# Second half-batch's block-0 projections moved into TensorE's prologue gaps, GpSimd scales from unit 1 on, VectorE reordered

**Profiler page.** How to read it: one execution, slowest core, us unless ns; L and a number is a source line. 1 busy time by engine, 2 the same in 40 slices (tenths; PEclk the granted TensorE clock), 3 DMA queues, 4 the chain that set the end, 5 groups by cost and what they waited for, 6 DMA issues and landing times.

```text
span 226.5 us, 10273 instructions
## 1 busy us (share of the span) xinstructions
PE 214.1 (95%) x4334; PEld 184.4 (81%) x4334; DVE 190.7 (84%) x394; ACT 159.3 (70%) x341; POOL 64.5 (28%) x104
## 2 busy tenths in 40 slices
PE   7899999999999999999999899999999999999883
PEld 7759986678889887788878788888888888888673
DVE  6688558689899996899995999999999989999960
ACT  2853136765667777777868688888888888888662
POOL 7958424002005323622272040005003100500241
PEclk9999569999999999999999999999999999999999
DMA  5920000000000000100010001001000100000011
GB/s 159 256 37 4 1 3 0 1 3 3 4 3 3 3 3 3 38 3 1 6 38 4 0 6 38 4 0 35 0 0 0 35 0 0 18 17 0 3 38 38
DMA packets 5392, 4.57 MB, mean 20 GB/s; under 512 B 1969, under 2 KB 5266, under 8 KB 5362
## 3 DMA queue, kind: packets, MB, share of 16 engines
q1 hardware_dynamic: 5248, 4.13, 6.9%
q10 hardware_dynamic: 114, 0.00, 0.0%
HBM read 2.56 MB, written 1.57 MB: 18 GB/s over the span
## 4 chain that ended last, share of the span: by engine, by line
PE 51%; DVE 31%; POOL 6%; issue 6%; ACT 5%; DVEq 0%; POOLq 0%; ACTq 0%
PE banks L1028 8%; PE banks L1013 7%; PE banks L1039 6%; PE banks L1071 6%; PE banks L1056 6%; PE banks L994 5%; PE banks L1005 5%; DVE ssum L1487 3%; PE banks L781 3%; DVE smax L1496 3%; DVE score L1493 3%; DVE ssum L1466 2%; DVE score L1498 2%; PE banks L805 2%; DVE score L1480 2%
## 5 line engine op out<-in xcount | busy, mean ns | idle before, releaser
L510 POOL TENSOR_TENSOR fin_img<-fin,x 96x96 f32<-96x96 f32 (+2 forms) x28 | 20.4, 758 | 79.5 <-ACT fin L701 79.5
L678 ACT ACTIVATE score<-score 128x768 f32<-128x768 f32 x32 | 26.8, 838 | 11.8 <-DVE score L1498 6.1
L684 ACT ACTIVATE prob_t<-banks 128x768 f32<-128x768 f32 x32 | 25.9, 811 | 9.8 <-PE banks L1039 9.7
L1462 DVE TENSOR_TENSOR score<-banks,bias 128x768 f32<-128x768 f32 x24 | 23.0, 957 | 9.4 <-PE banks L1028 8.8
L1071 PEld LDWEIGHTS banks<-o_sb,wout_sb 128*96 128x96 f32 x192 | 24.0, 163 | 8.1 <-issue 4.3
L1028 PE MATMUL banks<-k_sb,q_sb 32*64 32x64 f32 x1536 | 29.7, 221 | 0.7 <-DVE score L1493 0.6
L1028 PEld LDWEIGHTS banks<-k_sb,q_sb 32*64 32x64 f32 x1536 | 25.9, 132 | 5.1 <-issue 2.4
L1013 PE MATMUL banks<-wqkv_sb,xn 128*128 128x384 f32 x64 | 29.2, 538 | 0.4 <-ACT q_sb L659 0.4
L994 PE MATMUL banks<-xn,wqkv_sb 128*128 128x128 f32 x192 | 27.1, 277 | 1.5 <-ACT v_sb L674 1.1
L1039 PE MATMUL banks<-ident,score 128*128 128x128 f32 x192 | 26.3, 273 | 1.7 <-DVE score L1480 1.7
L1005 PE MATMUL banks<-xn,wqkv_sb 128*128 128x128 f32 x192 | 26.7, 275 | 0.0
(11 more groups left out here) (163 smaller groups left out, 340.6 us busy)
## 6 DMA issues: line engine op xcount, KB each, us to landing
out<-fin_img SPq DMA_DIRECT2D x7, 192.0 KB, 2.1
x_sb<-in_x SPq DMA_DIRECT2D x4, 192.0 KB, 3.7
x_sb<-in_x SPq DMA_DIRECT2D x2, 384.0 KB, 6.5
wqkv_sb<-in_L_conv_w_qkv SPq DMA_DIRECT2D x1, 432.0 KB, 6.4
bias<-in_L_conv_pos_emb SPq DMA_DIRECT2D x16, 2.0 KB
w_sb<-in_L_conv_W SPq DMA_DIRECT2D x1, 180.0 KB
wout_sb<-in_L_conv_w_out SPq DMA_DIRECT2D x1, 144.0 KB, 7.0
interp_sb<-in_interp SPq DMA_DIRECT2D x1, 128.0 KB, 6.6
```

Source lines behind the costliest of these rows:

```text
L678: a.activation(score[:, u[1], :, :], score[:, u[1], :, :], ACT.Exp).then_inc(s_ex, 1)
L684: a.activation(prob_t[:, u[1] % 2, :, :, :, :].rearrange("p h t b c -> p (h t b c)").rearrange("p (x c) -> p x c", x=2), home[:, :, 0:HALF ...
```

**Starting point.**

| what | value |
|---|---|
| median time of 3 runs | 227.01 us |
| the profiled execution: its time, its span | 228.33 us, 226.5 us |
| busy TensorE / VectorE / ScalarE / GpSimd | 214.1 / 190.7 / 159.3 / 64.5 us |
| VectorE busy in 20 to 30, 30 to 40, 40 to 50 us | 6.14, 7.39, 7.47 us of 10 |
| VectorE busy in 50 to 110 us | 55.5 us of 60 |
| TensorE busy in 150 to 170 us | 20.00 us of 20, 491 matmuls |
| VectorE's sums of units 0 and 4 begin | 50.87 us, 76.05 us |

**Reference program.**

```python
def _L0_conv_ref(x, W1, b1, W2, b2, sim_alpha, sim_beta):      # clustering block, 4 heads of 24
    y = jnp.einsum('bchw,cd->bdhw', x, W1) + b1[None, :, None, None]
    # y -> p (points) and two (k, v) streams, per head
    for i in range(NMOD):
        k, v = (r[i, 0], r[i, 1])
        kc = _pool(k, CL, CL).reshape(b, HD, M_PER).transpose(0, 2, 1)
        vc = _pool(v, CL, CL).reshape(b, HD, M_PER).transpose(0, 2, 1)
        ka = _pool(k, AG, AG).reshape(b, HD, AG * AG)
        va = _pool(v, AG, AG).reshape(b, HD, AG * AG).transpose(0, 2, 1)
        # similarity -(distance), one-hot (i == 0) or softmax weights, weighted sums of va
        aggs.append(_cluster_agg(ka, kc, va, vc, hard=i == 0))
    agg = jnp.concatenate(aggs, axis=1)
    pa = _pool(p, AG, AG).reshape(b, HD, AG * AG)
    sim = sim_alpha[None, :, None] * _cosine(agg, pa) + sim_beta[None, :, None]
    assign = jax.nn.softmax(sim, axis=1)
    out = jnp.einsum('bmc,bmn->bcn', agg, assign).reshape(b, HD, AG, AG)
    out = jax.image.resize(out, (b, HD, H, W), method='bilinear')
    return jnp.einsum('bchw,co->bohw', out, W2) + b2[None, :, None, None]

def _L1_conv_ref(x, w_qkv, w_out, b_out, pos_emb):             # shifted 8x8 windows, 12 heads of 32
    qkv = xs @ w_qkv
    dots = jnp.einsum('bhwid,bhwjd->bhwij', q, k) * SCALE
    dots = dots + pos_emb[REL[..., 0], REL[..., 1]]            # and the two window masks
    attn = jax.nn.softmax(dots, axis=-1)
    out = jnp.einsum('bhwij,bhwjd->bhwid', attn, v)
    out = out @ w_out + b_out

x = x + _L0_conv_ref(_gn(x), ...)      # _gn: group norm over 3 channels x 256 pixels
x = x + _L1_conv_ref(_gn(x), ...)
```

**Patch.** TensorE makes the keys, points, values, point norms and similarities of half 1 in the prologue, from the normalised pooled images, instead of between the first attention units. Values of half 1 get banks 4 and 5 and are both moved by ScalarE, which also normalises all 8 pooled images of half 1. The pad of `wqkv_sb` and `xn` is set later on GpSimd. Some statistics go through other banks. GpSimd scales the probabilities of units 1 to 11 instead of 4 to 11. VectorE's stream is put in another order. The number of `keep_warm` matmuls after the first 32 goes from 23 to 20, at other places. Cut to its core:

```diff
-GPSIMD_SCALES = range(4, 12)
+GPSIMD_SCALES = range(1, 12)
-        values_in = [[bank[4], bank[5]], [left[1], right[1]]]
+        values_in = [[bank[4], bank[5]]] * 2
-        means_in = [[bank[0], bank[6]], [bank[4], bank[4], bank[6]]]
-        vars_in = [[bank[1], bank[6]], [bank[5], bank[7][:, 256:], bank[7]]]
-        by_vector = [5, 2]
+        means_in = [[bank[0], bank[6]], [bank[7][:, 256:], bank[7][:, 320:], bank[6]]]
+        vars_in = [[bank[1], bank[6]], [bank[7][:, 256:], bank[7][:, 320:], bank[7]]]
+        by_vector = 5
...
@@ GpSimd @@
+            inverse_root(0, 1)
+            root_points(0)
+            root_norms(0)
+            pool.wait_ge(e_norms_root, 1)
             chain(g_.memset(wqkv_sb[C:128, :], 0.0))
             g_.memset(xn[C:128, :, :, :], 0.0).then_inc(s_padded, 1)
             pool.wait_ge(s_padded, 1)
-            root_points(0)
-            root_norms(0)
-            inverse_root(0, 1)
...
@@ ScalarE @@
             run((root_vars, normalise_pooled, move_clusters, move_keys0, move_keys1, move_points, square_points,
-                 soft_exps, move_values, move_last_values, move_features, assign_exps), 0)
-            normalise_pooled(1, left_out=1)
+                 soft_exps, move_values, move_last_values), 0)
+            residual(2)
+            normalise_pooled(1)
+            move_features(0)
+            run((move_keys0, move_clusters), 1)
+            assign_exps(0)
+            run((move_values, move_keys1), 1)
             move_up(0)
-            normalise_pooled(1, done=PI - by_vector[1] - 1)
-            residual(2)
-            run((move_keys0, move_clusters), 1)
+            run((move_points, square_points), 1)
             residual(3)
+            move_last_values(1)
...
-                    run((move_keys1, move_points, square_points), 1)
...
-            within = {1: (soft_exps, move_values), 4: (move_features,),
+            within = {1: (soft_exps,), 4: (move_features,), 5: (assign_exps,), 6: (move_up,)}
...
@@ TensorE @@
             keep_warm(11)
-            run((project_clusters, project_keys0, project_keys1, project_points, similarities, project_values_left,
-                 project_values_right, point_norms), 0)
+            run((project_clusters, project_keys0, project_keys1), 0)
+            group_means(0, 1)
+            run((project_points, similarities), 0)
+            group_vars(0, 1)
+            run((project_values_left, project_values_right, point_norms), 0)
+            keep_warm(2)
             run((hard_sums, soft_sums), 0)
-            group_means(0, 1)
-            keep_warm(4)
+            keep_warm(6)
             run((cluster_norms, point_products, project_features), 0)
-            group_vars(0, 1)
+            keep_warm(3)
+            project_keys0(1)
             keep_warm(3)
             spread_norms(0)
-            keep_warm(10)
+            run((project_clusters, project_values_left, project_keys1), 1)
             upsample(0)
-            keep_warm(2)
+            project_points(1)
             mix_features(0, (0, 1))
-            project_keys0(1)
-            keep_warm(2)
+            point_norms(1)
+            similarities(1)
             group_means(1, 0)
-            project_clusters(1)
+            keep_warm(2, bank[5])
             group_vars(1, 0)
             mix_features(0, (2, 3))
-            keep_warm(2, bank[4])
+            keep_warm(4, bank[5])
+            project_values_right(1)
             project_q((0, 0))
             project_k((0, 0), True)
             project_v((0, 0))
-            project_keys1(1)
 
             pe.wait_ge(e_x1, PP)
             scores((0, 0))
-            project_points(1)
             project_q((0, 1))
+            group_means(1, 1)
             project_k((0, 1), True)
             project_v((0, 1))
             scores((0, 1))
-            group_means(1, 1)
             project_q((0, 2))
+            group_vars(1, 1)
             project_k((0, 2), True)
             project_v((0, 2))
-            similarities(1)
-            group_vars(1, 1)
             scores((0, 2))
...
@@ VectorE @@
             aggregate(0, 0)
+            x_stats(8, 10)
             center(0, 0)
-            run((invert_std, pooled_scales, normalise_pooled), 0)
-            x_stats(8, 12)
-            cluster_keys(0)
-            x_stats(12, 16)
-            run((hard_weights, soft_weights, move_point_norms), 0)
+            x_stats(10, 11)
+            invert_std(0)
+            pooled_scales(0)
+            x_stats(11, 14)
+            run((normalise_clusters, normalise_pooled), 0)
+            x_stats(14, 16)
             aggregate(0, 1)
+            run((cluster_keys, square_keys), 0)
+            center(0, 1)
+            hard_weights(0)
+            variance(0, 1)
+            run((soft_weights, move_point_norms), 0)
+            pooled_scales(1)
             cluster_features(0)
...
+            window_bias()
+            move_norms(0)
+            normalise_clusters(1)
+            run((point_cosines, invert_norms, cosines), 0)
+            cluster_keys(1)
             assignment(0)
-            normalise_pooled(1)
+            square_keys(1)
             move_up(0)
-            window_bias()
...
-            cluster_keys(1)
...
+            second = {0: (hard_weights,), 1: (soft_weights,), 2: (cluster_features,),
...
-            for n in range(LEAD * WINDOWS):
+            run(second[0], 1)
+            for n in range(1, LEAD * WINDOWS):
                 if n in GPSIMD_SCALES:
-                    soften_with_gpsimd(n)
+                    inverse_sums(n)
+                    add_bias(n + 1)
+                    maxima(n + 1)
+                    subtract(n + 1)
                 else:
```

More of the change, by code:

```diff
@@ L489, in _ @@
             pool.wait_ge(s_padded, 1)
-            root_points(0)
-            root_norms(0)
-            inverse_root(0, 1)
             window_masks()
             inverse_root(1, 0)
+            root_points(1)
             inverse_root(1, 1)
-            root_points(1)
-            root_norms(1)
             def unroll(t):
@@ L524, in _ @@
                 scale_probs(n)
+                if n == 3:
+                    root_norms(1)
             inverse_root(1, 2)
@@ L567, in root_vars, with normalise_pooled @@
                 a.activation(table[:, 1:2], zeros[:, 0:1], ACT.Exp)
-            def normalise_pooled(g, left_out=0, done=0):
+            def normalise_pooled(g):
                 act.wait_ge(e_scale, g + 1)
                 act.wait_ge(e_pool, g + 2)
-                for b in range(PI * g + by_vector[g] + done, PI * (g + 1) - left_out):
+                for b in range(PI * g + (by_vector, 0)[g], PI * (g + 1)):
                     a.activation(xp[0:C, b, :], pool_sb[:, b, :], ACT.Identity, bias=shift[:, b:b + 1],
@@ L736, in _ @@
             normalise((0, 1))
[L738 to L744, removed]
-                    run((move_keys1, move_points, square_points), 1)
-                if w == 1:
-                    exps((0, 0))
+            move_q((0, 0))
+            move_k((0, 0))
+            move_v((0, 0))
+            normalise((0, 2))
+            normalise((0, 3))
+            move_q((0, 1))
+            move_k((0, 1))
+            exps((0, 0))
+            move_v((0, 1))
+            for move in (move_q, move_k, move_v):
+                move((0, 2))
             act.wait_ge(s_small, 48)
             exps((0, 1))
-            within = {1: (soft_exps, move_values), 4: (move_features,),
-                      5: (assign_exps,), 6: (move_up,)}
+            within = {1: (soft_exps,), 4: (move_features,), 5: (assign_exps,), 6: (move_up,)}
             late = {0: (other_pairs,)}
@@ L789, in group_means @@
                 pe.wait_ge(e_mv[norm], n + 1)
+                if (norm, n) == (1, 0):
+                    pe.wait_ge(e_k1_sb, PARTS)
                 mm(means_in[norm][n][0:C, 0:size(norm, n)], group_mean[:, :], mv[:, members[norm][n], 0], start=True,
@@ L1124, in _ @@
             scores((0, 1))
-            group_means(1, 1)
             project_q((0, 2))
+            group_vars(1, 1)
             project_k((0, 2), True)
             project_v((0, 2))
-            similarities(1)
-            group_vars(1, 1)
             scores((0, 2))
-            within = {0: (point_norms, project_values_left), 1: (hard_sums,), 2: (cluster_norms, point_products),
-                      3: (project_features, spread_norms), 5: (upsample,), 6: (mix_pairs(0, 1),), 7: (mix_pairs(2, 3),), 9: (last_means,), 10: (last_vars,)}
-            late = {0: (project_values_right,), 1: (soft_sums,)}
+            pe.wait_ge(e_v0_l, PARTS)
+            pe.wait_ge(e_v0_r, PARTS)
+            within = {1: (hard_sums,), 2: (cluster_norms, point_products), 3: (project_features, spread_norms),
+                      5: (upsample,), 6: (mix_pairs(0, 1),), 7: (mix_pairs(2, 3),), 9: (last_means,), 10: (last_vars,)}
+            late = {1: (soft_sums,)}
             for n in range(LEAD * WINDOWS):
```

(84 more changed lines are left out.)

9 lines of the change are left out of this document (removed).

**Estimate beforehand.** It took the chain to the first scores (37 to 50 us), then VectorE (50 to 110 us), as bounds, with TensorE behind. 227.0 - 2.5 - 2.8 + 1.0 = 222.7 us, range 219.5 to 226.0 us.

**Effect.** Slower: a run takes 2.4% more time than it did.

The changed kernel took 231.64 us (median of 4 runs, 230.70 to 234.08), beside 227.66 us for the kernel before (median of 4, 226.97 to 228.39). The ratio is 1.0238, with a 95% interval of 1.0183 to 1.0292: slower, by about 2.4%, though the interval leaves open whether by more or less than 2%. The ratio is of fast runs of the two kernels alone, so it is not the quotient of the two medians (1.0175).

The account below looks back on a forecast made before the run.

Parts of the forecast that it names:

- 3.1 us off the path to the first scores, I count 2.5: Up to the first scores: second-half keys, points and ScalarE's points work go into the prologue, 3.1 us off, 2.5 counted.
- 2.8 us from VectorE's offloaded work: VectorE stretch, 50 to 110 us: three scalings to GpSimd, 2.2 us net, right-values copy to ScalarE, 0.56 us: 2.8 us faster.
- 1 us for the longer prologue: Prologue: keys ahead of the spread norms and points ahead of the mixing delay the half 0 chain, costing 1 us.
- The way to the other side: Prologue at low clock, half 0 chain 3 us later, first steps wait for GpSimd: 228.5 us; over 1% slower: 0.09.

**Why the prediction was wrong.**

The prediction was 222.7 us, in a range of 219.5 to 226.0 us, with a chance of 0.76 of being faster. The kernel took 231.6 us. The main cause that a run shows is VectorE's new order in the first two units of attention, through the waits that it made for TensorE: with that order alone put back the kernel took 228.4 us, 1.0081 of the kernel before instead of 1.0238, and no other part put back alone gave back as much. It is not the whole. About 1 us of this is the order at the same clock. The rest went with a higher clock, which is not shown to be the order's doing. The way to the first scores also grew.

**The order, and what hung on it.** The prediction counted what VectorE no longer has to do, and not when it does what is left. The changed order puts the subtraction of unit 1 behind the second half's variance and behind the sums and the scaling of unit 0, so it starts at 57.07 us instead of 53.17. ScalarE's stream is in order, so the exponentials of unit 1 held up the move of unit 0's turned probabilities, and the bias of unit 2 and with it the scores of unit 3 came late. TensorE worked for 1.16 us of the 4 us from 58 to 62 us (before, all 4). A unit's turn is TensorE's transposition of its probabilities, which ends its softmax. From the turn of unit 0 to that of unit 2 the changed kernel needed 15.73 us instead of 13.52. In four variants of the changed kernel no half clock lay in the first of these two steps. It took 7.34 us with four fillers left out ahead of the first queries and the right values projected later, and 8.16 with GpSimd's earlier scaling undone, both with the new order (in the changed kernel 8.10). With the old order it took 5.56 us where only that was put back, and 6.37 where units 0 to 3 were put back whole (before, 6.60). With VectorE's statistics of two images put back instead, the scores of unit 2 came at 53.63 us, as early as before (53.78), and the turn of unit 2 was still 3.3 us late, partly at half clock: this loss does not need the late start.

**The clock.** Every execution comes with its mean granted clock, and the times go with it:

| mean clock | before, us | changed, us | three variants with the new order, us | VectorE's order put back, us | units 0 to 3 put back, us |
|---|---|---|---|---|---|
| 0.970 to 0.971 | 229.1 to 229.3 | 230.7, 231.6, 231.7 | 232.3 to 233.8 | | 231.0, 231.6 |
| 0.975 to 0.978 | 228.2 to 228.4 | | 230.2 to 231.8 | 229.2 to 230.0 | 228.8, 229.9 |
| 0.982 to 0.985 | 226.7 to 227.0 | | 229.0 to 229.7 | 228.2, 228.2, 228.5 | |
| 0.992 | 225.8 to 226.3 | | | 227.2, 227.8, 228.1 | |

The three variants are the changed kernel with four fillers left out and the right values projected later, with GpSimd scaling from unit 4 on only, and with VectorE's statistics of images 8 and 9 put back. The last column has VectorE's old order too. The column of before has the runs that went with the experiments. Three of the four runs of the changed kernel were at 0.970 and one at 0.956 (234.1 us). The kernel with only VectorE's order put back was at 0.975 to 0.992, and most runs of the kernel before lay at 0.977 to 0.992. From 0.984 to 0.970 the kernel before loses 2.3 us. So about half of the measured 4 to 5 us is lower clock, and about 2 us are left at the same clock.

Between kernels with the new order and kernels with the old one the difference at the same clock is about 1 us: ten runs of 230.2 to 231.8 us against six of 228.8 to 230.0 at 0.975 to 0.978, and four of 229.0 to 229.7 against three of 228.2 to 228.5 at 0.982 to 0.985. The rest of the 3.3 us between the medians of 231.6 and 228.4 us is the higher clock of the latter kernel (0.970 to a median of 0.983, worth some 2.2 us by the column of before). That the old order brings the higher clock is not shown: with units 0 to 3 put back whole, VectorE's order with them, the clock was at 0.970 to 0.978 and the kernel took 230.4 us. Nor is it shown that the idle TensorE in 58 to 62 us brings the half clock behind it at 63 us. Such a stretch shows in the changed kernel and in the one with the statistics put back, and in neither kernel with VectorE's old order. But in two others that kept the new order, the one with four fillers left out (TensorE busy for 1.16 us of 57 to 61) and the one with GpSimd's scaling undone (2.48 us of 58 to 62), none followed.

The Trainium skill ("TensorE: Matmul & The Clock Gate", Part 1, The HAM clock gate) says that the default state is throttled, that activity releases it, and that the point of change varies from run to run. In this case one and the same kernel varied too, from 224.6 us at a mean clock of 1.000 to 231.5 us at 0.963 for the kernel before. With activity the traces agree in part: the fall at 63 us comes behind idle time, and that of the kernel before at 22.3 us comes in a stretch where TensorE shows as busy for 2.81 of the 3 us before the fall and for 10.00 us of 10 behind it.

**Step: "3.1 us off the path to the first scores, I count 2.5".** This step failed in sign. The keys and the points did leave the places between the first attention matmuls, and from the scores of unit 0 to those of unit 2 the changed kernel needs 7.73 us instead of 9.48, a gain of 1.75 us. But the work went into the queue ahead of the first queries: these began 3.7 us later. In the profiled executions the first mixing came at 34.45 us against 34.63, and the stretch behind it grew. The point norms and similarities delay the first means by 0.6 us (38.18 against 37.61), and the second mixing, four fillers and the right values follow in 5.2 us at the half clock, while the input of the queries is ready at 41.65 us. With the fillers and the values taken out from there the queries began 3.1 us earlier but ran at half clock themselves, and the kernel gained nothing that can be told (231.9 us).

**Step: "2.8 us from VectorE's offloaded work".** This step failed too. It took VectorE's busy share of 55.5 us of 60 for a bound. GpSimd scaling from unit 1 on, alone, made no difference (227.8 us against 227.0 by the medians, ratio 0.9997, and 226.9 against 226.7 to 227.0 us at the same clock). Behind unit 2 TensorE is the next bound, right at VectorE's: in the changed kernel the step from unit 4 to unit 5 has no work of the second half on TensorE and takes 5.05 us, which is what its seven pieces in the chain of waits come to (turn 0.66, queries 0.67, keys 0.67, mixing 0.66, scores 0.90, values 0.84, output 0.67). From the turn of unit 2 to that of unit 12 the changed kernel took 57.6 us, the kernel before 58.6: 1 us gained where 2.8 were counted. GpSimd also takes 1.47 us for a scaling that took VectorE 0.95, and in its order the sums stand ahead of the next bias, so the step from unit 1 to unit 2 is about 1 us longer with it (7.89 against 6.92 us on the kernel before). That used up the gain.

**Step: "1 us for the longer prologue".** The mechanism was right, its place and size were not. In the profiled executions it shows behind the first mixing, 3.2 us at the scores of unit 0. But the kernel before had all its 10.2 us of half clock ahead of that mixing, and took 228.3 us with them and 224.6 us at a mean clock of 1.000. So, as an estimate, its first mixing at full clock would come some 3.7 us earlier than 34.63, near 31 us. In three kernels with the moved projections whose clock was full up to 37 us it came at 33.58 to 33.90. By that estimate the prologue itself grew by 2.5 to 3 us where 1 us was counted, and the half clock of the kernel before hid it. The way to the other side that the prediction named, a low clock in the longer TensorE queue and first steps that wait, is what happened in kind, but at 228.5 us it was sized 3 us too low and given too little chance. The fillers whose place the projections took were not free in the kernel before either: TensorE began the upsampling at 33.31 us, right behind the fillers, 1.3 us after its last input (VectorE's last operation on the assignment ended at 32.04 us).

**What stays open.** At the same clock, the kernel with VectorE's old order is still some 1.5 us slower than the kernel before (228.2 to 228.5 against 226.7 to 227.0 us at 0.984). Its first scores come 1.3 us later (45.57 against 44.30 us) although its profiled execution had 3.4 us of half clock and that of the kernel before 10.2. This points to the moved projections, but a kernel with that corrected was not run. Why the mean clock of the changed kernel is lower, and why the clock falls at 39 us with TensorE busy for the 3 us before it, was not settled. With four runs at 0.956 to 0.970 against six of 32 at 0.970 or lower for the kernel before, the lower clock may in part be chance.

**What to carry to other kernels.**

When several engines run in order, moving work off a busy engine can be worth nothing (here GpSimd's scaling of units 1 to 3, 227.8 us against 227.0): follow the one operation that the next engine waits for (here unit 1's subtraction) and see what is now ahead of it. Ask what bounds a stretch second: TensorE's own work per unit stood right behind VectorE's. And compare two traces at the same granted clock: a start that looked equal (34.45 against 34.63 us) had 3.4 us of half clock behind it in one kernel and 10.2 in the other.

**What the runs showed of the hardware.**

The granted clock fell in every profiled execution, for 3.4 to 13.6 us in all and at places that moved with small edits and between runs. The same kernel took 224.6 us at a mean clock of 1.000 and 229.2 at 0.970, a mean clock of 0.970 being some 13.6 us at half clock (6% of 227 us), so that each us of it cost a third of a us on average. A stretch under filling matmuls was not free: the kernel before had about 6.4 us of fillers in its 10.2 us of half clock and took 3.7 us more than at full clock (228.3 against 224.6), where the other 3.8 us could explain 1.9 us at most. In 22.5 to 32.5 us of the kernel before, the clock was at half while TensorE showed 10.00 us busy of 10, so a full busy row does not say that the clock is high.

GpSimd's power operation took longer with more columns: 0.72 us for 96x2, 1.32 for 96x6, 1.65 for 96x8 and 2.93 for 128x16.
